# A graph-attention and mixture-of-experts kernel on one core: the expert's second-layer result split straight from its bank, and the last expert finished by halves and by tiles

## The chip, the cores and the metric

The kernel runs on one core of one Trainium2 chip. The time is the device time of one execution in microseconds (us). The kernel before was timed three times beside its profiled execution.

## The reference, cut to what matters

4096 tokens of 256 values go through one attention layer over a 4096 x 4096 adjacency mask, and then through this part, in which token block `e` (two runs of 256 tokens, `m` = 0 and 1) belongs to expert `e` of 8:

```
h = gelu(tok @ fc1_w[e].T + fc1_b[e])        # 512 x 256 -> 512 x 1024
y = h @ fc2_w[e].T + fc2_b[e]                # 512 x 1024 -> 512 x 256
out = x + gelu(y @ next_w.T + next_b)        # 512 x 256 -> 512 x 256
```

All in float32. `tok` is the block after layer norm, an attention projection and a residual.

## The kernel before, in words

Every matrix product is made of three matmuls in a fast float32 format: an operand `a` is kept as a high part `a_hi` (a copy rounded to that format) and a low part `a_lo = a - a_hi`, and the product is hi*hi + hi*lo + lo*hi (`split_product`, lines 48 to 55). Each operand that is computed on the chip so costs one operation for its high part, mostly on ScalarE (ACT), and one subtraction for its low part, on VectorE (DVE) or GpSimd (POOL).

The attention takes the first 840 us or so. Then come the 8 experts, about 35 us each, with the instructions of each engine written out by hand in a fixed order; semaphores join the engines. In expert `e`:

- TensorE (PE), `expert` (line 1649): for each of 8 hidden blocks `j` the first layer (`first_layer`, 6 matmuls of 512 columns into one of two banks, `mb_ps` or `mt_ps`), and two blocks behind it the second layer (`second_layer`, line 1599: for each half `k` of the 256 outputs 3 matmuls of 512 columns that add to the bank `y_ps[k]`; the profile calls these banks `u_ps`). At j = 1 and j = 3 it makes the last layer of the expert before (`last_layer`, line 1611, once for each run `m`: 12 matmuls of 256 columns into bank `kept_ps`). In between it projects, turns and attends the tokens of block `e+1` (`project`, `turn_normed`, `turn_first`, `attend`; 256-column matmuls into the `s_ps` banks). It ends with the second layer of j = 5, 6 and 7, each with both halves.
- ACT, `expert` (line 1333): gelu and `h_hi` for each `j`; `e_hi`, the high part of the weights of the next expert; parts of the next tokens. At the end (lines 1366 to 1375) two operations `yf[k] = y_ps[k] + b2` and then two copies `y_hi[k]` of `yf[k]`.
- DVE, `expert` (line 1046): `h_lo` for each `j`, and for the next block combine, residual, moments, `normalise` (line 979, `xn` and `xf`) and `nT_lo`, which `attend` waits for; at the end `y_lo[k] = yf[k] - y_hi[k]` (line 1085). `last_bias` (line 1001) adds `next_b` to each 128-token tile `s` of the last layer's result, giving `zt`.
- POOL: `e_lo`, the low part of the weights, and the output addition `o4 = zg + x1` of all experts but the last.
- SyncE's queue (SPq) issues every DMA; it stores each run's output, 256 KB, with one DMA (`store`, line 478).

After the last expert nothing is left to lie beside the end. PE makes the last layer of both runs (line 1769), run 0 in `kept_ps` and run 1 in `mb_ps`; DVE adds the bias, ACT makes the gelu of a whole run (`last_gelu`, line 1306), DVE adds x of a whole run (line 1220), and two DMAs store.

Of the kernel before, what the change touches and what calls it, by code (L numbers as in the profile page):

```python
# [4 lines left out]
fp32 = mybir.dt.float32  # L5
fp32r = mybir.dt.float32r
uint8 = mybir.dt.uint8
ALU = mybir.AluOpType
# [4 lines left out]
P = 128  # L13
# [44 lines left out]
def gnn_moe_kernel(nc, x, mx, mxT, adj, wlqT, wlkT, wgkT, wgqT, wgv, bgv, wes, wlv, blv, wev, bev,  # L58
# [15 lines left out]
    with ctx:  # L74
# [284 lines left out]
        def centred_in(t):  # L359

            y = t - LAG + AHEAD
            if y < LAST:
# [44 lines left out]
        h_lo = spent("h_lo", [P, HR, CH], fp32r)  # L407
        yf = spent("yf", [P, KD, CH])

# [21 lines left out]
             "nthi_ready", "ntlo_ready", "att_done", "xft_done", "xaf_ready", "xa_ready", "xthi_ready", "xtlo_ready"))  # L431
        (fc1_done, gelu_done, hhi_ready, hlo_ready, y_half_done, fc2_done, y_ready, yhi_ready, ylo_ready, z_done, zt_ready, zg_ready,
         o_ready, x1_saved, x1_moved) = (sem(n) for n in (
             "fc1_done", "gelu_done", "hhi_ready", "hlo_ready", "y_half_done", "fc2_done", "y_ready", "yhi_ready", "ylo_ready",
             "z_done", "zt_ready", "zg_ready", "o_ready", "x1_saved", "x1_moved"))

        def last_layer_bank(e, m):

            return h_ps[0] if e == E - 1 and m == 1 else zp_ps

        with nc.Block() as block:
            @block.sync
            def _(sp):
# [28 lines left out]
                def load_tokens(n):  # L472

                    wait(sp, x1_ready, 2 * n)
                    load_results(n)
                    load_inputs(n)

                def store(e):
# [162 lines left out]
                for e in range(E + 1):  # L641
                    if e + 2 < E:
                        load_tokens(e + 2)
                    if e > 0:
                        store(e - 1)
                    if e < E:
                        sp.wait_ge(x1_saved, 16 * e + 16)
                        if e == 0:
                            sp.wait_ge(kt_ready, 4 * BLOCKS)
                            sp.dma_start(kt_dram[BLOCKS - 1], kt_out[:, :, :]).then_inc(kt_stored, 16)  # L650
                            sp.wait_ge(kt_stored, 16 * BLOCKS)
                            sp.wait_ge(u_stored, 32 * BLOCKS)
                        wait(sp, o_ready, 2 * e)
                        sp.dma_start(x1_here[:, :, :], x1_mid[:, :, :]).then_inc(x1_moved, 16)
                    if e + 1 < E:
                        save(e + 1)
                    if e + 2 < E:
                        for i in range(4):
                            load_weights(e + 2, i)
# [3 lines left out]
                for m in range(2):  # L663
                    sp.wait_ge(out_stored[m], 16 * E)

# [168 lines left out]
            def _(dve):  # L834
# [166 lines left out]
                def last_bias(e, m):  # L1001
                    dve.wait_ge(z_done, 2 * e + m + 1)
                    if e == m == 0:
                        dve.wait_ge(w_late, 48)
                    wait(dve, zg_ready, 2 * e + m - 1)
                    for s in range(2):
                        nc.vector.tensor_tensor(zt[:, m, s], last_layer_bank(e, m)[:, s * D:(s + 1) * D], nextb_b[:, :], ALU.add).then_inc(zt_ready, 1)

# [37 lines left out]
                def expert(e):  # L1046
# [36 lines left out]
                    for k in range(KD):  # L1083
                        dve.wait_ge(yhi_ready, 2 * e + k + 1)
                        low(y_lo[:, k], yf[:, k], y_hi[:, k], ylo_ready)

# [129 lines left out]
                for m in range(2):  # L1216
                    dve.wait_ge(zg_ready, 2 * (E - 1) + m + 1)
                    dve.wait_ge(out_stored[m], 16 * (E - 1))
                    dve.wait_ge(x1_moved, 16 * E)
                    nc.vector.tensor_tensor(o4[:, m], zg[:, m], x1_here[:, 2 * m:2 * m + 2], ALU.add).then_inc(o_ready, 1)  # L1220

            @block.scalar
            def _(act):
# [74 lines left out]
                def high_input(n, q):  # L1298
# [5 lines left out]
                    high(xT_hi[:, n % 2, :, qs], (ap_ps, vp_ps)[q][:, :].rearrange("p (k c) -> p k c", k=KD), xthi_ready)  # L1304

                def last_gelu(e, m):
                    act.wait_ge(zt_ready, 4 * e + 2 * m + 2)
                    wait(act, o_ready, 2 * e + m - 1)
                    nc.scalar.activation(zg[:, m], zt[:, m], ACT.Gelu).then_inc(zg_ready, 1)
# [23 lines left out]
                def expert(e):  # L1333
                    n = e + 1
                    for j in range(HB):
# [28 lines left out]
                        if e == 0 and j == 6:  # L1364
                            scaled_rows(BLOCKS - 1)
                    for k in range(KD):
                        if k == 0:
                            act.wait_ge(y_half_done, e + 1)
                        else:
                            act.wait_ge(fc2_done, 8 * e + 8)  # L1370
                        nc.scalar.activation(yf[:, k], y_ps[k][:, :], ACT.Identity, bias=b2_c[:, 2 * e + k:2 * e + k + 1]).then_inc(y_ready, 1)
                    wait(act, z_done, 2 * e)
                    for k in range(KD):
                        act.wait_ge(y_ready, 2 * e + k + 1)
                        high(y_hi[:, k], yf[:, k], yhi_ready)

# [82 lines left out]
                for m in range(2):  # L1459
                    last_gelu(E - 1, m)  # L1460

            @block.tensor
            def _(pe):
# [134 lines left out]

                def second_layer(e, j):
                    pe.wait_ge(hlo_ready, 8 * e + j + 1)  # L1600
                    if j == 0:
                        wait(pe, y_ready, 2 * e)
                    for k in range(KD):
                        ks = slice(D + k * P, D + (k + 1) * P)
                        last = split_product(nc, y_ps[k][:, :], [(e_hi[:, j, ks], e_lo[:, j, ks])],
                                             [(h_hi[:, j % HR], h_lo[:, j % HR])], start=j == 0, stop=j == HB - 1)
                        if j == HB - 1 and k == 0:
                            last.then_inc(y_half_done, 1)
                    last.then_inc(fc2_done, 1)

                def last_layer(e, m):
                    if m == 0:
                        pe.wait_ge(ylo_ready, 2 * e + 2)
                    if e == m == 0:
                        pe.wait_ge(w_late, 48)
                    bank = last_layer_bank(e, m)
                    if bank is zp_ps:
                        wait(pe, zt_ready, 4 * e + 2 * m)
                    for s in range(2):
                        ts = slice((2 * m + s) * P, (2 * m + s + 1) * P)  # L1620
                        last = split_product(nc, bank[:, s * D:(s + 1) * D],
                                             [(y_hi[:, k, ts], y_lo[:, k, ts]) for k in range(KD)],
                                             parts(w_hi, w_lo, WNEXT, slice(None)))
# [25 lines left out]
                def expert(e):  # L1649
                    n = e + 1  # L1650
                    for j in range(HB):
# [7 lines left out]
                        if n < E:  # L1659
# [12 lines left out]
                            if j == 6:  # L1672
                                attend(n, 1)
                                turn_first(n, 1)
                    for j in range(HB - 3, HB):
                        second_layer(e, j)

# [89 lines left out]
                for e in range(E):  # L1767
                    expert(e)
                for m in range(2):
                    last_layer(E - 1, m)  # L1770

# [35 lines left out]
```

## Time and profile before

| | us |
|---|---|
| median of 3 runs | 1114.46 (1113.06 to 1114.56) |
| the profiled execution's own time | 1113.44 |
| its span, first to last instruction | 1111.6 |
| PE busy in it | 1058.7 (95%) |
| DVE busy | 855.8 (77%) |
| POOL busy | 713.7 (64%) |
| ACT busy | 558.1 (50%) |
| mean granted TensorE clock | 0.983 |

The span is what the trace covers; 1.8 us of the execution's time lie outside it. In the trace a matmul's line gives its start and duration; matmuls are pipelined, so that the next one starts before the end of the last. The granted clock is a share of 2.4 GHz: 1.00 is the upper level and 0.50 is 1.2 GHz. In the timelines "x2" is two instructions merged into one line, with the time from the start of the first to the end of the second.

### The profile page before, as it was taken

The numbers are of one execution on the slowest core, as the hardware profiler recorded it, in microseconds if no ns is written. First come the engines' busy times: TensorE is split into PE (matmuls) and PEld (weight loads), VectorE is DVE, ScalarE is ACT, GpSimd is POOL, SyncE is SP. The second block draws the span as 40 slices with busy tenths as digits, with TensorE's granted clock in tenths as the row PEclk, the third lists the DMA queues.
The fourth block names the chain that finished last, engine by engine and source line by source line (L and its number), as shares of the span: only waits on it lengthen the run. The fifth ranks groups of instructions, "written<-read, shape, count | busy, mean of one in ns | idle before, by whom it ended". The sixth has DMA issues, their size and how long they took to land.

```text
span 1111.6 us, 15940 instructions
## 1 busy us (share of the span) xinstructions
PE 1058.7 (95%) x5060; PEld 882.6 (79%) x5060; DVE 855.8 (77%) x1523; ACT 558.1 (50%) x994; POOL 713.7 (64%) x713
## 2 busy tenths in 40 slices
PE   6877899999999999999999999998898999999997
PEld 4755688888888888888888888877786888888886
DVE  5768988788888878878979878887885775577642
ACT  5544144444444445444444444456666466755573
POOL 5656586687777777768768677677583455554550
PEclk8998999999999999999999999998999999999998
DMA  8694543443453444444435434359735636654421
GB/s 269 206 336 144 186 133 125 141 161 129 156 166 124 147 165 143 139 146 158 151 133 171 137 128 162 128 182 349 265 122 187 229 122 238 228 190 163 160 76 57
DMA packets 102086, 187.70 MB, mean 169 GB/s; under 512 B 10226, under 2 KB 41843, under 8 KB 101747
## 3 DMA queue, kind: packets, MB, share of 16 engines
q1 hardware_dynamic: 102002, 186.69, 49.4%
q8 instruction: 40, 0.66, 0.2%
q14 instruction: 44, 0.35, 0.1%
HBM read 147.29 MB, written 30.98 MB: 160 GB/s over the span
## 4 chain that ended last, share of the span: by engine, by line
PE 81%; DVE 7%; issue 4%; ACT 3%; DMA 3%; POOL 2%; SPq 1%; DVEq 0%; ACTq 0%; POOLq 0%
PE u_ps L1488 20%; PE s_ps L52 11%; PE s_ps L54 11%; PE s_ps L53 11%; PE u_ps L1495 10%; PE u_ps L54 2%; PE u_ps L52 2%; PE u_ps L53 2%; DMA v_scratch<-vst 1%; PE mb_ps L52 1%; PE mb_ps L54 1%; PE mb_ps L53 1%; PE s_ps L1552 1%; PE mt_ps L53 1%; PE mt_ps L52 1%
## 5 line engine op out<-in xcount | busy, mean ns | idle before, releaser
L681 POOL TENSOR_TENSOR p_lo<-p_all,p_hi 128x512 fp32r<-128x512 f32 x224 | 295.0, 1317 | 158.2 <-PE u_ps L1495 94.8
L1228 ACT ACTIVATE p_hi<-scores 128x512 fp32r<-128x512 f32 x224 | 141.6, 632 | 337.4 <-DVE scores L841 337.2
L855 DVE TENSOR_TENSOR scores<-s_ps,bias 128x512 f32<-128x512 f32 x256 | 175.8, 687 | 96.3 <-PE s_ps L54 85.0
L1488 PE MATMUL u_ps<-p_hi,v_in 128*128 128x512 f32 x896 | 241.0, 391 | 0.0
L52 PE MATMUL s_ps<-q_hi,lnT_hi 128*128 128x512 f32 x512 | 203.4, 397 | 10.4 <-DVE scores L855 8.4
L54 PE MATMUL s_ps<-q_hi,lnT_lo 128*128 128x512 f32 x512 | 201.1, 393 | 0.0
L53 PE MATMUL s_ps<-q_lo,lnT_hi 128*128 128x512 f32 x512 | 201.1, 393 | 0.0
L1488 PEld LDWEIGHTS u_ps<-p_hi,v_in 128*128 128x128 f32 x896 | 167.2, 188 | 34.0
L673 POOL TENSOR_SCALAR bias<-adj 128x512 f32<-128x512 uint8 x256 | 164.5, 644 | 13.1 <-DVE scores L855 13.1
L841 DVE TENSOR_TENSOR scores<-scores,mb_ps 128x512 f32<-128x512 f32 x256 | 171.8, 677 | 0.8 <-PE mb_ps L1514 0.8
L869 DVE TENSOR_TENSOR kept_ps<-kept_ps,scores 128x512 f32<-128x512 f32 x232 | 162.3, 699 | 8.0
L1495 PE MATMUL u_ps<-p_lo,v_in 128*128 128x512 f32 x448 | 138.1, 389 | 0.2 <-POOL p_lo L681 0.2
L1234 ACT ACTIVATE p_all<-scores 128x512 f32<-128x512 f32 x224 | 138.0, 616 | 0.0
L707 POOL TENSOR_TENSOR e_lo<-raw,e_hi 128x512 fp32r<-128x512 f32 x64 | 84.4, 1321 | 78.4 <-ACT e_hi L1260 78.4
L52 PEld LDWEIGHTS s_ps<-q_hi,lnT_hi 128*128 128x128 f32 x512 | 97.1, 190 | 32.8 <-DVE scores L855 10.5
L54 PEld LDWEIGHTS s_ps<-q_hi,lnT_lo 128*128 128x128 f32 x512 | 97.1, 190 | 20.7
L53 PEld LDWEIGHTS s_ps<-q_lo,lnT_hi 128*128 128x128 f32 x512 | 97.2, 190 | 19.6
L1495 PEld LDWEIGHTS u_ps<-p_lo,v_in 128*128 128x128 f32 x448 | 84.0, 188 | 18.2 <-POOL p_lo L681 0.6
L52 PE MATMUL u_ps<-h_hi,e_hi 128*128 128x512 f32 x128 | 50.0, 390 | 1.3 <-DVE h_lo L931 1.3
L54 PE MATMUL u_ps<-h_hi,e_lo 128*128 128x512 f32 x128 | 49.9, 389 | 0.0
L53 PE MATMUL u_ps<-h_lo,e_hi 128*128 128x512 f32 x128 | 49.8, 389 | 0.0
L681 POOL TENSOR_TENSOR low_scores<-scores,p_late 128x512 fp32r<-128x512 f32 x23 | 31.1, 1363 | 22.6 <-ACT scores L1234 22.5
(207 smaller groups left out, 1814.2 us busy)
## 6 DMA issues: line engine op xcount, KB each, us to landing
v_in<-v_scratch SPq DMA_DIRECT2D x118, 512.0 KB, 3.7
adj<-in_adj SPq DMA_DIRECT2D x64, 256.0 KB, 3.8
raw<-in_wffn SPq DMA_DIRECT2D x32, 512.0 KB, 4.9
v_scratch<-vst SPq DMA_DIRECT2D x8, 1024.0 KB, 5.9
mx<-in_mx SPq DMA_DIRECT2D x18, 256.0 KB, 6.9
xg<-in_x SPq DMA_DIRECT2D x8, 512.0 KB, 5.8
mg_raw<-in_mxT SPq DMA_DIRECT2D x16, 256.0 KB, 4.1
uhi_scratch<-uT_high SPq DMA_DIRECT2D x8, 512.0 KB, 2.7
```

Of the source, the lines that this page charges most:

```text
L52: nc.tensor.matmul(out, l_hi, r_hi, start=start and k == 0, stop=False)
L53: nc.tensor.matmul(out, l_hi, r_lo, start=False, stop=False)
L54: last = nc.tensor.matmul(out, l_lo, r_hi, start=False, stop=stop and k == n - 1)
L673: nc.gpsimd.tensor_scalar(bias[:, t % 2], adj8[:, t // 4 % 2, t % 4 * CH:(t % 4 + 1) * CH], -MASKED, MASKED, ALU.mult, ALU.add).then_inc(b ...
L681: nc.gpsimd.tensor_tensor(out=low_part(y), in0=whole_part(y), in1=high_part(y).bitcast(fp32), op=ALU.subtract).then_inc(plo_ready, 1)
L841: nc.vector.tensor_tensor(scores[:, y % SLOTS], scores[:, y % SLOTS], mb_ps[:, :], ALU.subtract).then_inc(centred, 1)
L855: nc.vector.tensor_tensor(scores[:, t % SLOTS], s_ps[t % 3][:, :], bias[:, t % 2], ALU.add).then_inc(masked, 1)
L869: nc.vector.tensor_tensor(top_keys[:, :] if k == LASTS else kept_ps[:, :], kept_ps[:, :], scores[:, t % SLOTS], ALU.max).then_inc(kept, 1)
L1228: nc.scalar.activation(high_part(y), scores[:, y % SLOTS], ACT.Exp, scale=SCALE).then_inc(phi_ready, 1)
L1234: nc.scalar.activation(whole_part(y), scores[:, y % SLOTS], ACT.Exp, scale=SCALE).then_inc(pall_ready, 1)
L1488: nc.tensor.matmul(u_ps[d][:, :], values[:, x % 2, at:at + P], high_part(x), start=k == 0 and part == 0, stop=False)
L1495: last = nc.tensor.matmul(u_ps[d][:, :], values[:, x % 2, d * P:(d + 1) * P], low_part(x), start=False, stop=k == LASTS)
```

## The change

In every expert, `yf` is dropped. ACT writes `y_hi[k] = y_ps[k] + b2` from the bank with the bias, rounded to the fast format, in one operation; DVE makes `y_lo[k] = (y_ps[k] + b2) - y_hi[k]` in one `scalar_tensor_tensor` that reads the bank. The banks are so free for the next expert's second layer when `ylo_ready` says so, and ACT's wait for the last layer before (`z_done`) now stands ahead of its reading of the banks.

In the last expert, PE makes the second layer of j = 6 and 7 first for half 0 and then for half 1, and the last layer by halves: all four tiles' contribution of half 0, in four banks (`quarter_banks`), then that of half 1, tile by tile. The bias, the gelu, the addition of x and the store are each made per tile of 128 tokens, so that there are 4 gelus of 256 columns in place of 2 of 512, 4 additions in place of 2, and 4 stores of 128 KB in place of 2 of 256 KB.

```diff
-def last_layer_bank(e, m):
-    return h_ps[0] if e == E - 1 and m == 1 else zp_ps
+quarter_banks = [xt_ps, vp_ps, ap_ps, zp_ps]
+def last_layer_bank(e, m, s):
+    return quarter_banks[2 * m + s][:, 0:D] if e == E - 1 else zp_ps[:, s * D:(s + 1) * D]
...
+        def store_last():
+            for m in range(2):
+                for s in range(2):
+                    sp.wait_ge(o_ready, 2 * (E - 1) + 2 * m + s + 1)
+                    sp.dma_start(out[bass.ds(m * (N // 2) + (E - 1) * RUN + s * P, P)], o4[:, m, s]).then_inc(out_stored[m], 16)
         def store(e):
...
-            if e > 0:
+            if 0 < e < E:
...
+            if e == E:
+                store_last()
             if e < E:
...
         for m in range(2):
-            sp.wait_ge(out_stored[m], 16 * E)
+            sp.wait_ge(out_stored[m], 16 * E + 16)
...
         def last_bias(e, m):
-            dve.wait_ge(z_done, 2 * e + m + 1)
+            if e < E - 1:
+                dve.wait_ge(z_done, 2 * e + m + 1)
             if e == m == 0:
...
             for s in range(2):
-                nc.vector.tensor_tensor(zt[:, m, s], last_layer_bank(e, m)[:, s * D:(s + 1) * D], nextb_b[:, :], ALU.add).then_inc(zt_ready, 1)
+                if e == E - 1:
+                    dve.wait_ge(z_done, 2 * e + 2 * m + s + 1)
+                nc.vector.tensor_tensor(zt[:, m, s], last_layer_bank(e, m, s), nextb_b[:, :], ALU.add).then_inc(zt_ready, 1)
         def beside(i):
...
                 dve.wait_ge(yhi_ready, 2 * e + k + 1)
-                low(y_lo[:, k], yf[:, k], y_hi[:, k], ylo_ready)
+                nc.vector.scalar_tensor_tensor(out=y_lo[:, k], in0=y_ps[k][:, :], scalar=b2_c[:, 2 * e + k:2 * e + k + 1],
+                                               in1=y_hi[:, k].bitcast(fp32), op0=ALU.add, op1=ALU.subtract).then_inc(ylo_ready, 1)
         def first_moments(g):
...
         for m in range(2):
-            dve.wait_ge(zg_ready, 2 * (E - 1) + m + 1)
             dve.wait_ge(out_stored[m], 16 * (E - 1))
             dve.wait_ge(x1_moved, 16 * E)
-            nc.vector.tensor_tensor(o4[:, m], zg[:, m], x1_here[:, 2 * m:2 * m + 2], ALU.add).then_inc(o_ready, 1)
+            for s in range(2):
+                dve.wait_ge(zg_ready, 2 * (E - 1) + 2 * m + s + 1)
+                nc.vector.tensor_tensor(o4[:, m, s], zg[:, m, s], x1_here[:, 2 * m + s], ALU.add).then_inc(o_ready, 1)
...
+        def last_gelus(m):
+            for s in range(2):
+                act.wait_ge(zt_ready, 4 * (E - 1) + 2 * m + s + 1)
+                nc.scalar.activation(zg[:, m, s], zt[:, m, s], ACT.Gelu).then_inc(zg_ready, 1)
         def last_gelu(e, m):
...
+            wait(act, z_done, 2 * e)
             for k in range(KD):
...
                     act.wait_ge(fc2_done, 8 * e + 8)
-                nc.scalar.activation(yf[:, k], y_ps[k][:, :], ACT.Identity, bias=b2_c[:, 2 * e + k:2 * e + k + 1]).then_inc(y_ready, 1)
-            wait(act, z_done, 2 * e)
-            for k in range(KD):
-                act.wait_ge(y_ready, 2 * e + k + 1)
-                high(y_hi[:, k], yf[:, k], yhi_ready)
+                nc.scalar.activation(y_hi[:, k], y_ps[k][:, :], ACT.Identity, bias=b2_c[:, 2 * e + k:2 * e + k + 1]).then_inc(yhi_ready, 1)
         def normalise(g):
...
         for m in range(2):
-            last_gelu(E - 1, m)
+            act.wait_ge(o_ready, 2 * (E - 1))
+            last_gelus(m)
...
-        def second_layer(e, j):
+        def second_layer(e, j, halves=range(KD)):
             pe.wait_ge(hlo_ready, 8 * e + j + 1)
             if j == 0:
-                wait(pe, y_ready, 2 * e)
-            for k in range(KD):
+                wait(pe, ylo_ready, 2 * e)
+            for k in halves:
                 ks = slice(D + k * P, D + (k + 1) * P)
...
                     last.then_inc(y_half_done, 1)
-            last.then_inc(fc2_done, 1)
+                if k == KD - 1:
+                    last.then_inc(fc2_done, 1)
+        def final_layer(k):
+            pe.wait_ge(ylo_ready, 2 * (E - 1) + k + 1)
+            for m in range(2):
+                for s in range(2):
+                    ts = slice((2 * m + s) * P, (2 * m + s + 1) * P)
+                    last = split_product(nc, quarter_banks[2 * m + s][:, 0:D], [(y_hi[:, k, ts], y_lo[:, k, ts])],
+                                         [(w_hi[:, WNEXT, k], w_lo[:, WNEXT, k])], start=k == 0, stop=k == KD - 1)
+                    if k == KD - 1:
+                        last.then_inc(z_done, 1)
         def last_layer(e, m):
...
                 pe.wait_ge(w_late, 48)
-            bank = last_layer_bank(e, m)
-            if bank is zp_ps:
-                wait(pe, zt_ready, 4 * e + 2 * m)
+            wait(pe, zt_ready, 4 * e + 2 * m)
             for s in range(2):
...
-                last = split_product(nc, bank[:, s * D:(s + 1) * D],
+                last = split_product(nc, last_layer_bank(e, m, s),
...
-            for j in range(HB - 3, HB):
-                second_layer(e, j)
+            if n < E:
+                for j in range(HB - 3, HB):
+                    second_layer(e, j)
+            else:
+                second_layer(e, HB - 3)
+                second_layer(e, HB - 2, [0])
+                second_layer(e, HB - 1, [0])
+                second_layer(e, HB - 2, [1])
+                second_layer(e, HB - 1, [1])
         def fold(out, done):
...
-        for m in range(2):
-            last_layer(E - 1, m)
+        for k in range(KD):
+            final_layer(k)
 def kernel(**inputs):
```

## Rows read from the trace of the kernel before

**Rows 1.** Windows: stretch, length, busy us per engine, PEclk, DMA share, GB/s.

```profile
900.00:1100.00 200.00, 198.69 (x1149) 175.04 (x1148) 126.16 (x255) 123.43 (x219) 94.64 (x89) 1.00 0.46 158
```

**Rows 2.** Waits of PE, 840 to 1112: releaser, us, times, longest.

```profile
PE s_ps L52 <- DVE nT_lo L931: 3.2, 2, 2.1
PE kept_ps L52 <- DVE y_lo L931: 2.6, 1, 2.6
PE mb_ps L52 <- issue: 1.6, 1, 1.6
```

**Rows 3.** Timeline, ends of experts 1 and 6: start, us, what, [idle].

```profile
898.65 1.14 ACT L1260 ACTIVATE y_hi<-yf 128x512 fp32r<-128x512 f32 x2
899.00 0.39 PE L54 MATMUL mb_ps<-xT_hi,e_lo 128*128 128x512 f32 x1
899.70 0.65 ACT L1338 ACTIVATE mb_ps<-mb_ps,b_c 128x512 f32<-128x512 f32 x1
...
1076.46 0.19 PEld L52 LDWEIGHTS kept_ps<-w_hi,y_hi 128*128 128x128 f32 x1 [0.33 <-DVE y_lo L931]
```

**Rows 4.** Timeline of experts 1 and 2, tokens normalised and attended.

```profile
877.87 1.71 DVE L979 TENSOR_SCALAR xf<-x_next,cmv,crstd 128x256 f32<-128x256 f32 x2
877.95 1.49 POOL L707 TENSOR_TENSOR e_lo<-raw,e_hi 128x512 fp32r<-128x512 f32 x1 [0.47 <-ACT e_hi L1260]
...
913.48 1.70 DVE L979 TENSOR_SCALAR xn<-x_next,cmv,crstd 128x256 f32<-128x256 f32 x2
915.11 0.73 DVE L979 TENSOR_SCALAR xf<-x_next,cmv,crstd 128x256 f32<-128x256 f32 x2
917.02 0.68 DVE L931 TENSOR_TENSOR nT_lo<-s_ps,nT_hi 128x512 fp32r<-128x512 f32 x1
918.32 0.28 PE L52 MATMUL s_ps<-nT_hi,w_hi 128*128 128x256 f32 x1
919.63 0.28 PE L54 MATMUL s_ps<-nT_hi,w_lo 128*128 128x256 f32 x1
```

**Rows 5.** Windows: the ten microseconds round the wait for nT_lo in expert 1.

```profile
880.00:890.00 10.00, 8.50 (x38) 7.53 (x39) 4.72 (x9) 4.53 (x8) 3.00 (x3) 0.83 1.01 362
```

**Rows 6.** Timeline of the tail, h_lo to the last matmul.

```profile
1095.98 0.69 DVE L931 TENSOR_TENSOR h_lo<-mt_ps,h_hi 128x512 fp32r<-128x512 f32 x1 [2.03 <-ACT h_hi L1260]
1096.49 0.39 PE L52 MATMUL u_ps<-h_hi,e_hi 128*128 128x512 f32 x1
1097.62 0.39 PE L54 MATMUL u_ps<-h_hi,e_lo 128*128 128x512 f32 x1
1098.05 1.37 ACT L1371 ACTIVATE yf<-u_ps,b_c 128x512 f32<-128x512 f32 x2 [2.10 <-PE u_ps L54]
1099.96 1.29 DVE L931 TENSOR_TENSOR y_lo<-yf,y_hi 128x512 fp32r<-128x512 f32 x2 [3.30 <-ACT y_hi L1260]
1101.31 0.58 PE L52 MATMUL kept_ps<-w_hi,y_hi 128*128 128x256 f32 x1 [2.62 <-DVE y_lo L931]
1106.39 0.41 PE L54 MATMUL mb_ps<-w_hi,y_lo 128*128 128x256 f32 x1
```

**Rows 7.** Groups by line and form, 850 to 1112: busy us, mean ns.

```profile
L947 DVE SCALAR_TENSOR_TENSOR comb<-s_ps,coef,kt 128x256 f32<-128x256 f32 x24 | 11.4, 475 | 0.0
```

**Rows 8.** Timeline of the tail, from the last matmul on.

```profile
1106.84 0.76 DVE L1007 TENSOR_TENSOR zt<-mb_ps,nextb_b 128x256 f32<-128x256 f32 x2 [1.80 <-PE mb_ps L54]
1107.51 1.47 DVE L1220 TENSOR_TENSOR o<-zg,x_here 128x512 f32<-128x512 f32 x2
1107.63 0.63 ACT L1309 ACTIVATE zg<-zt 128x512 f32<-128x512 f32 x1 [1.93 <-DVE zt L1007]
```

**Rows 9.** Windows: the last layer of the last expert.

```profile
1101.40:1106.80 5.40, 5.40 (x24) 5.11 (x24) 0.76 (x2) 0.63 (x1) 0.00 (x0) 0.50 0.00 0
```

**Rows 10.** Output DMA issues: ns min/median/max, first and last start; landing.

```profile
L481 SPq DMA_DIRECT2D result<-o x16: 372/384/640, 883.7 to 1109.0; - x16
DMA to landing us min/median/max: 2.1/2.4/8.2
```

More of the change, by code:

```diff
@@ L407, in gnn_moe_kernel @@
         h_lo = spent("h_lo", [P, HR, CH], fp32r)
-        yf = spent("yf", [P, KD, CH])
         flow = region(flow_at, uT_at)
@@ L431, in gnn_moe_kernel @@
              "nthi_ready", "ntlo_ready", "att_done", "xft_done", "xaf_ready", "xa_ready", "xthi_ready", "xtlo_ready"))
-        (fc1_done, gelu_done, hhi_ready, hlo_ready, y_half_done, fc2_done, y_ready, yhi_ready, ylo_ready, z_done, zt_ready, zg_ready,
+        (fc1_done, gelu_done, hhi_ready, hlo_ready, y_half_done, fc2_done, yhi_ready, ylo_ready, z_done, zt_ready, zg_ready,
          o_ready, x1_saved, x1_moved) = (sem(n) for n in (
-             "fc1_done", "gelu_done", "hhi_ready", "hlo_ready", "y_half_done", "fc2_done", "y_ready", "yhi_ready", "ylo_ready",
+             "fc1_done", "gelu_done", "hhi_ready", "hlo_ready", "y_half_done", "fc2_done", "yhi_ready", "ylo_ready",
              "z_done", "zt_ready", "zg_ready", "o_ready", "x1_saved", "x1_moved"))
-        def last_layer_bank(e, m):
-            return h_ps[0] if e == E - 1 and m == 1 else zp_ps
+        quarter_banks = [xt_ps, vp_ps, ap_ps, zp_ps]
+        def last_layer_bank(e, m, s):
+            return quarter_banks[2 * m + s][:, 0:D] if e == E - 1 else zp_ps[:, s * D:(s + 1) * D]
         with nc.Block() as block:
```

## The prediction, as put on record before the result was known

> **What bounds the kernel now.** The first question is which engine sets the pace where the change works, so the windows come first: over 200 us of the experts PE is busy for 198.69 us, at a granted clock of 1.00 [rows 1]. ACT, from which the change takes work, is busy for 123.43 us of these and DVE for 126.16. The second view is the list of PE's waits over all the experts and the tail [rows 2]: 3.2 us in two waits for `nT_lo`, 1.6 us in one at the end of expert 0, 2.6 us in one for `y_lo`, and nothing else above 1.3 us. So PE sets the time from expert 2 to expert 6, and a shorter operation on ACT is worth only what PE waits for it. The third view is the timeline of the places where the change touches: an expert's end, twice, and the tail.
>
> **Part 1: the split of y in experts 0 to 6.** Removed: two ACT copies per expert, which take 1.14 us as a pair; added: DVE's `y_lo` reads the bank and adds the bias. At the end of expert 1 ACT works at `y_hi` until 899.79, and the next gelu, whose bank was made by the matmul that starts at 899.00 and ends at 899.39, starts at 899.70 [rows 3]. After the change ACT is free earlier, so the gelu starts at 899.43, some 0.27 us earlier. Nobody on PE waits for it: PE has 24 matmuls of the projections to do next. What PE does wait for is `y_lo` in expert 7, which has no projections: the row of 1076.46 shows a weight load idle for 0.33 us before it. As the matmul ahead of it had still to end, I count 0.1 us. The same value stands for all seven ends: gain 0.1 us, with bounds 0 and 0.33.
> A wait is added in form only: the second layer's first block now waits for `ylo_ready`, but the last layer of the expert before, ahead of it in PE's order, waits for the same count already. ACT's earlier wait for `z_done` is for matmuls made at j = 3, four blocks earlier. At the end of expert 0 PE waited 1.6 us for `xT_lo`, which DVE makes before `y_lo`; this stays.
>
> **What else could shift.** DVE is full from the gelu on until `nT_lo`. In expert 2 it ends `nT_lo` at 917.70 and PE wants it at 918.32, a slack of 0.6 us. In expert 1 the slack is gone: `xf`, which takes 0.73 us for its two in expert 2, takes 1.71 us while POOL makes `e_lo` beside it [rows 4], and PE waits 2.1 us and then has its clock lowered: the ten microseconds from 880 show 0.83, so 1.7 us of full clock are lost [rows 5]. Such an event costs 3.8 us. In experts 2 to 6 the change moves DVE's chain forward by 0.27 us at most, and POOL's `e_lo` that follows ACT with it, so the slack grows or stays: cost 0, bounds 0 and 3.8 for one such event. Expert 1's own follows DVE work that the change doesn't touch, and stays.
>
> **Part 2: the tail, step by step, on the clock of the trace [rows 6].**
> *Matmuls of the second layer.* From 1096.49 to 1097.62 five starts pass, 0.226 us each. Before, j = 7 starts at 1097.17; its half 0 now comes three matmuls earlier, at 1096.49, but `h_lo` of j = 7 ends at 1096.67, and DVE to PE takes 0.06 (`y_lo` ends at 1101.25, the matmul starts at 1101.31). So half 0 of j = 7 starts at 1096.73: a new wait of 0.24 us with the six matmuls of half 1 and everything behind them. Its last matmul starts at 1097.18.
> *Half 0.* Before, that matmul started at 1097.62 and ACT at 1098.05, so 0.43 later; now ACT starts at 1097.61. One operation with bias takes 0.69 us (1.37 for two): `y_hi[0]` is there at 1098.30, and DVE starts at 1098.35. The trace has no `scalar_tensor_tensor` of 512 columns that reads a bank; a plain subtraction takes 0.69, and one of 256 columns takes 475 ns [rows 7] where the plain addition of that size takes about 0.42, half of the 0.76 us pair with its overlap [rows 8]. Bounds 0.69 and 0.95 (two of 256); I take 0.75, the plain one and the difference of 0.06, since the column count and not the operator makes the time. `y_lo[0]` ends at 1099.10, PE can start at 1099.16.
> *Half 1.* Its six matmuls start from 1097.41 on, the last at 1098.55, and end at 1098.94. `y_hi[1]` 1098.98 to 1099.67, `y_lo[1]` 1099.72 to 1100.47, PE may go on at 1100.53.
> *The last layer.* Before, its 24 matmuls start after 2.6 us without a matmul, and at a granted clock of 0.50 [rows 9]: from 1101.31 to 1106.39, 0.22 us each. In expert 2, at 1.00, eleven starts of the same size take 1.31 us, 0.12 each [rows 4]. Now PE's gaps are 0.24 and 0.22 us. The trace has a gap of 1.6 us at the end of expert 0, and PE ran on at full clock behind it; so I take 0.12 us. Half 0: 1099.16 to 1100.60, which covers `y_lo[1]`. Half 1 starts at 1100.60; its tiles' last matmuls start at 1100.84 and then every 0.36 us until 1101.92, and the last ends at 1102.20.
> *Behind PE.* DVE follows by 0.04 (1106.80 to 1106.84). The four `zt` keep up with 0.36 each, since a pair takes 0.76: the last runs from 1102.24 to 1102.65. A gelu of 512 columns takes 0.63 [rows 8], one of 256 lies between 0.31 and 0.63; the last then ends between 1102.99 and 1103.31. DVE makes `o4` of tiles 0, 1, 2 meanwhile, from 1102.60 on, at 0.35 each (the pitch of the `zt`); tile 3 starts at 1103.65, with its gelu done at either bound, and ends at 1104.06. Before, the last `o4` ended at 1108.98. This is 4.9 us.
> *A rule weighed here.* The rows show two 256-column additions in 0.76 us and one of 512 in 0.69: the halves cost 0.07 us. The Trainium skill, page "VectorE: DVE Perf Modes", section "The TRN2 errata — SBUF-src ops pay a fixed extra latency per instruction", speaks against small tiles: each instruction pays a latency of its own, and tiles of 512 elements and more are advised. By it the four additions would be done at 0.42 each, without overlap, and the end comes 0.2 us later than I have it.
> *Stores.* The last issue before was at 1109.0 and the span ended at 1111.6, so 2.6 us; an issue takes 0.38, the landing 2.1 at least [rows 10]. Now four issues follow one another. At 0.35 between tiles and about 0.47 for an issue with its wait, the last one starts at 1104.41 and not at 1104.08. A landing of half the bytes is shorter by 0 to 0.4, I take 0.2: end at 1106.8. Bounds: 1106.2 and 1107.4.
> The page "DMA: Bandwidth & Descriptors" of the Trainium skill, section "Rules for kernel authors", advises to coalesce small transfers, since each pays some 2 us whatever its size; what that would do if these were paid one after another is the second rival below.
>
> **Sum.** 1111.6 - 1106.8 = 4.8 us in the tail, 0.1 at the ends of the experts: the span becomes 1106.7, and with the 1.8 us outside it the profiled execution's 1113.44 becomes 1108.6. The median of the runs, 1114.46, is 1.0 above that execution and would become 1109.6; of the four executions two lie near each value. I predict 1109.1 between them. The kernel's own scatter makes 0.2%, or 2.2 us, about the least change that can be told from none.
>
> **The rivals.**
> *The clock stays low.* If the granted clock falls in the last layer in spite of the short gaps, its 24 matmuls take 0.22 instead of 0.12 us. For: it stood at 0.50 there before. Against: then PE had been idle for 2.6 us. Half 0 then ends at 1101.7, half 1 at 1104.5: 2.3 us back, 1111.4.
> *The stores are paid one after another.* Two more stores than before at 2.1 us each are 4.2 us: 1113.3, no change. For: four issues within 1.5 us from one queue. Against: the two of before were issued within 0.8 us and the second was not late.
> *Slower: the collision of expert 1 comes in others.* If the 0.27 us by which ACT runs ahead makes POOL's `e_lo` fall on `xf` in experts 2 to 6, each costs 3.8 us. Place: line 979 beside line 707. From the second such expert on the tail's gain is gone; all five cost 19 us and give 1128. Against: `e_lo` there waits for an ACT operation behind PE's turning, which doesn't move.
> *The copies gave more.* If ACT's 1.1 us per expert were on the path after all, 7.7 us more would be won and the time were 1101.4. Against: PE's 198.69 of 200.
>
> **How the numbers follow.** Forecast 0.72; clock low 0.10; stores in turn 0.05, and as much for other ways in which the tail's gain comes to less than 2.2 us; collisions 0.05, two or more; more than forecast 0.03. Faster: 0.72 + 0.10 + 0.03 = 0.85; same 0.10; slower 0.05. The range: the likeliest's own is 1107.9 (the tail ends at 1106.2, against the lower executions) to 1110.2 (at 1107.4, against the upper); it is widened to 1107.0 below and, to take in the low clock, to 1112.0 above.
>
> **What would show it.** After the change: no `yf`; PE's wait before the last layer not 2.6 us but two waits of about 0.2; the granted clock 1.00 until the last matmul, whose 24 take 0.12 us each; the last `o4` some 5.1 us after the last matmul of the second layer ends, where it was 10.3; and PE's waits for `nT_lo` two of 3.2 us together, as before. The prediction is wrong if the granted clock is 0.50 in the last layer, if the span behind the last `o4` is over 3.5 us, or if new waits of PE for `nT_lo` appear.

## The result, and the profile after

| | before | after |
|---|---|---|
| median of 5 runs (us) | 1114.56 (1113.06 to 1117.61) | 1109.95 (1109.3 to 1111.55) |
| ratio, 95% interval | | 0.996 (0.9942 to 0.9978) |
| profiled execution / its span | 1113.44 / 1111.6 | 1111.53 / 1109.7 |
| start of expert 0 (last copy of `u_ps` by ACT) | 825.06 | 828.03 |
| from there to the end of the last `h_lo` | 271.61 | 271.28 |
| the tail: from there to the end of the span | 14.93 | 10.39 |

The kernel is 4.6 us faster by the medians, 0.4%, where 1109.1 was predicted. The two profiled executions differ by only 1.9 us, and the lower half of the table says why: the one after came 2.97 us later to expert 0, in a part that the change doesn't touch; the experts gave back 0.33 and the tail 4.54 us. So the tail is read from one fixed point, the end of the last `h_lo` (1096.67 before, 1099.31 after), and not from the span. The span is recorded to 0.1 us, so a tail is known to about 0.05 us.

PE's waits from expert 0 on, after the change; columns as in [rows 2]:

```profile
PE s_ps L52 <- DVE nT_lo L940: 3.3, 2, 2.1
PE mb_ps L52 <- issue: 1.6, 1, 1.6
PE u_ps L52 <- DVE h_lo L940: 1.3, 1, 1.3
PE s_ps L52 <- DVE y_lo L1097: 0.3, 1, 0.3
```

The wait of 2.6 us of [rows 2] is gone, 0.3 us is left of it, and the others stand as they did. The end of expert 1, by the timeline:

```profile
900.22 1.31 ACT L1391 ACTIVATE y_hi<-u_ps,b_c 128x512 fp32r<-128x512 f32 x2 [0.87 <-PE u_ps L54]
901.78 0.39 PE L54 MATMUL mb_ps<-xT_hi,e_lo 128*128 128x512 f32 x1
902.20 0.66 ACT L1357 ACTIVATE mb_ps<-mb_ps,b_c 128x512 f32<-128x512 f32 x1 [0.67 <-PE mb_ps L54]
```

Where in [rows 3] the gelu came 0.31 us behind the end of its matmul, it now follows at 0.03 and ACT is idle for 0.67 us before it. The tail:

```profile
1098.62 0.69 DVE L940 TENSOR_TENSOR h_lo<-mt_ps,h_hi 128x512 fp32r<-128x512 f32 x1 [2.03 <-ACT h_hi L1274]
1098.91 0.39 PE L54 MATMUL u_ps<-h_hi,e_lo 128*128 128x512 f32 x1
1099.37 0.50 PE L52 MATMUL u_ps<-h_hi,e_hi 128*128 128x512 f32 x1
1099.71 0.39 PE L53 MATMUL u_ps<-h_lo,e_hi 128*128 128x512 f32 x1
...
1100.43 0.69 ACT L1391 ACTIVATE y_hi<-u_ps,b_c 128x512 fp32r<-128x512 f32 x1 [1.84 <-PE u_ps L54]
...
1101.15 0.75 DVE L1097 SCALAR_TENSOR_TENSOR y_lo<-u_ps,b_c,y_hi 128x512 fp32r<-128x512 f32 x1 [1.84 <-ACT y_hi L1391]
1101.32 0.39 PE L54 MATMUL u_ps<-h_hi,e_lo 128*128 128x512 f32 x1
...
1101.96 0.39 PE L52 MATMUL s_ps<-w_hi,y_hi 128*128 128x256 f32 x1 [0.25 <-DVE y_lo L1097]
1102.18 0.28 PE L53 MATMUL s_ps<-w_lo,y_hi 128*128 128x256 f32 x1
...
1104.82 0.28 PE L54 MATMUL kept_ps<-w_hi,y_lo 128*128 128x256 f32 x1
1105.19 0.41 DVE L1019 TENSOR_TENSOR zt<-kept_ps,nextb_b 128x256 f32<-128x256 f32 x1
1105.52 1.42 DVE L1234 TENSOR_TENSOR o<-zg,x_here 128x256 f32<-128x256 f32 x4
1105.96 1.81 SPq L483 DMA_DIRECT2D result<-o  x4
```

The reader is to see three things. The half 0 of j = 7 waits for `h_lo`: it starts at 1099.37, 0.46 us after the start before it, where the starts elsewhere are 0.23 apart. `y_hi` and `y_lo` of half 0 lie beside PE's half 1. And PE is idle for 0.25 us before the last layer, where [rows 6] had 2.62. The clock in the last layer, against 0.50 in [rows 9]:

```profile
1101.90:1104.90 3.00, 2.94 (x24) 2.93 (x24) 1.53 (x5) 0.79 (x2) 0.00 (x0) 1.00 0.02 5
```

### The profile page after: what moved, and what is told of

Its sections match the earlier page's. It is cut to its first block, busy times and chain, and to the rows that moved or that the text cites. A ratio compares the mean times of both kernels' runs of the same rounds, so it can differ in the third digit from the quotient of the medians.

```text
span 1109.7 us, 15929 instructions
## 1 busy us (share of the span) xinstructions
PE 1058.0 (95%) x5060; PEld 881.7 (79%) x5060; DVE 856.5 (77%) x1525; ACT 550.3 (50%) x980; POOL 714.2 (64%) x713
## 4 chain that ended last, share of the span: by engine, by line
PE 81%; DVE 7%; issue 4%; DMA 3%; ACT 3%; POOL 2%; SPq 1%; DVEq 0%; ACTq 0%; POOLq 0%
PE u_ps L1505 20%; PE s_ps L52 11%; PE s_ps L54 11%; PE s_ps L53 11%; PE u_ps L1512 10%; PE u_ps L52 2%; PE u_ps L54 2%; PE u_ps L53 2%; PE mb_ps L52 1%; DMA v_scratch<-vst 1%; PE mb_ps L53 1%; PE mb_ps L54 1%; PE mt_ps L52 1%; PE mt_ps L53 1%; PE mt_ps L54 1%
```

## The experiments

All tails below are from the end of the last `h_lo` to the end of the span of the profiled execution. The times of single executions lie up to 10 us apart, so where a kernel was run once, only its trace is used.

**1. The kernel before again** (`r_before`, unchanged).

> The kernel before once more, unchanged. It tells how much two executions differ where nothing was changed. The profiled execution after the change is 2.6 us late at its last h_lo and still 1.9 us shorter over its span. Theory: the 2.6 us come from the attention and what is loaded before it, not from the change; then this run's own times, too, lie up to 2 us apart, the start of expert 0 (the last copy of u_ps, at 825.06 us before and 828.03 after) moves between executions, and the stretch from there to the last h_lo keeps its 270.9 us and the tail behind it its 14.9 us. Rival: the change has slowed the attention; then the start of expert 0 is at 825.1 here, as before.

Ratio 1.0002 (0.998 to 1.0025). 31 executions of the kernel before on that chip went from 1110.6 to 1119.1 us, 10 of this one from 1111.1 to 1120.3. Expert 0 began at 827.97, the stretch after it took 271.65 us, so the later start is no work of the change. (The expectation counts this stretch to the start of the last `h_lo`, 0.69 us before its end.) But the tail was 13.88 us, not 14.93. The first and the last matmul of the last layer here, and then the window over it, as in [rows 9]:

```profile
1104.27 0.58 PE L52 MATMUL kept_ps<-w_hi,y_hi 128*128 128x256 f32 x1 [2.62 <-DVE y_lo L931]
...
1108.41 0.28 PE L54 MATMUL mb_ps<-w_hi,y_lo 128*128 128x256 f32 x1
```

```profile
1104.40:1108.60 4.20, 4.20 (x24) 4.08 (x24) 0.76 (x2) 0.58 (x1) 0.00 (x0) 0.67 0.01 4
```

The first takes 0.58 us, as in [rows 6]; the last takes 0.28 and not 0.41: in this execution the clock came back to 1.00 within the last layer, its 24 matmuls took 4.1 us from first to last start and not 5.1. The wait is the same, its price in clock is not. So the expected 14.9 us for the tail was missed.

**2. The split alone in experts 0 to 6** (`e_split06`), the edit in short:

```diff
-    yf[:, k] = y_ps[k] + b2 ; y_hi[:, k] = yf[:, k] ; y_lo[:, k] = yf[:, k] - y_hi[:, k]
+    if e < E - 1:  y_hi[:, k] = y_ps[k] + b2 ; y_lo[:, k] = (y_ps[k] + b2) - y_hi[:, k]
+    else:          as before
```

> Only the split of y from the bank in experts 0 to 6; the last expert and the tail as before. Theory: PE waits for none of these operations; the stretch from the start of expert 0 to the last h_lo goes from 270.9 to 270.6 us, the tail stays at 14.9 us, the time is 0 to 0.4 us lower and can't be told from none. Rival, the removed copies were on the path: 1.1 us per expert, 7 to 8 us in all.

Ratio 1.0006 (0.9987 to 1.0025), tail 14.06 us: nothing that can be told from none. From expert 0 to the last `h_lo` it took 269.67 us, 2.0 less than in `r_before`, where 0.3 was expected. This is not the split: PE's waits are the same, 2.1 us for `nT_lo` among them, but the clock did not fall behind that wait. The window over the wait and what follows, in `r_before`:

```profile
880.00:892.00 12.00, 9.90 (x45) 8.24 (x44) 7.48 (x13) 5.90 (x11) 4.48 (x5) 0.86 0.90 309
```

and in `e_split06`:

```profile
880.00:892.00 12.00, 9.87 (x60) 8.49 (x59) 6.51 (x11) 6.01 (x11) 6.43 (x6) 1.00 0.92 325
```

PE is busy for as long in both (9.90 and 9.87 us), at a granted clock of 0.86 and of 1.00: 12 us x 0.14 = 1.7 us of full clock, in which the second kernel made 60 matmuls and the first 45. Nor did the split keep the clock up: the kernel after makes these experts in the same way, and there the clock fell behind the same wait.

What the split itself brings is seen where PE would wait for `y_lo`, at the passage from expert 6 to expert 7. From the last `h_lo` of expert 6 to the fifth of expert 7 the three traces without the split (`before`, `r_before`, `e_busy`) took 16.70 or 16.71 us, and the eleven with it 16.51 to 16.53: 0.18 us. It arises at the first matmul of the last layer, which waits for `y_lo`: that one starts 0.30 us behind the start before it in `before` and 0.23 in `after`, and the one behind it follows at 0.22 and at 0.11. What else differs by some 0.1 us between executions is not the split's.

**3. The split in all 8 experts** (`e_split`): the same edit without the `else`.

> The split of y from the bank in all 8 experts; the tail's order, runs and stores as before. y_lo of half 1 is there 1.1 us earlier, so that PE is idle for about 1.6 us before the last layer and not for 2.6. Theory, the clock falls only behind the longer gap (it stayed at 1.00 behind gaps of 1.25 and 1.6 us at the end of expert 0): last layer at a granted clock of 1.00 and 0.12 us a matmul, the tail from 14.9 to 11.6 us. Rival, the clock falls at this place whatever the gap: 0.50, 0.22 us a matmul, the tail at 13.8 us.

Ratio 0.9986 (0.9968 to 1.0003), tail 11.60 us, as the theory had it. Timeline of its tail:

```profile
1102.13 0.38 PE L52 MATMUL kept_ps<-w_hi,y_hi 128*128 128x256 f32 x1 [1.60 <-DVE y_lo L1085]
1102.35 0.28 PE L53 MATMUL kept_ps<-w_lo,y_hi 128*128 128x256 f32 x1
...
1104.98 0.28 PE L54 MATMUL mb_ps<-w_hi,y_lo 128*128 128x256 f32 x1
1105.30 0.76 DVE L1007 TENSOR_TENSOR zt<-mb_ps,nextb_b 128x256 f32<-128x256 f32 x2 [0.68 <-PE mb_ps L54]
```

The gap is 1.60 us, the matmuls follow at 0.12 us and take 0.28 each to the end: full clock.

**4. The kernel before with the gap filled** (`e_busy`).

```diff
+    for i in range(11):
+        nc.tensor.matmul(xt_ps[:, :], e_hi[:, HB - 1, D:D + P], h_hi[:, HR - 1], start=True, stop=True)
     for m in range(2):
         last_layer(E - 1, m)
```

> The kernel before, with 11 matmuls of 512 columns put between the second and the last layer of the last expert; they write a bank that nobody reads and fill the 2.6 us in which PE waits for y_lo. Theory, the idle time lowers the clock: the last layer's 24 matmuls run at 1.00, 0.12 us each and not 0.22, and the tail is 2.2 us shorter, 12.7 us, with nothing else changed. Rival, the short matmuls of the last layer or the end of the kernel lower it: it stays at 0.50 and the tail at 14.9 us.

Tail 12.62 us; ratio 0.9994 (0.9976 to 1.0013), within which 1.3 to 2.3 us can't be seen. Timeline:

```profile
1099.75 2.65 PE L1770 MATMUL s_ps<-h_hi,e_hi 128*128 128x512 f32 x11
1102.54 0.39 PE L52 MATMUL kept_ps<-w_hi,y_hi 128*128 128x256 f32 x1
1102.76 0.28 PE L53 MATMUL kept_ps<-w_lo,y_hi 128*128 128x256 f32 x1
```

With PE at work through the gap, the last layer starts at the same place behind `h_lo` (4.66 us, against 4.64 before) and runs at full clock. So it was the idle gap, and not the kind of work or the end of the kernel, that lowered the clock; one execution shows this.

**5. Halves on PE, runs behind it** (`e_halves`): the kernel after with, in short,

```diff
-    dve.wait_ge(z_done, 2 * e + 2 * m + s + 1)         # each tile
+    dve.wait_ge(z_done, 2 * e + 2 * m + 2)             # each run
-    last_gelus(m), o4[:, m, s] = ..., store_last()
+    last_gelu(E - 1, m), o4[:, m] = ..., store(E - 1)
```

> The kernel after, with PE's order by halves, but behind PE everything per run as before: two additions of the bias when the run is done, one gelu of 512 columns, one o4 of 512, two stores. Theory: the order of PE and its clock bring nearly all of the tail's 3.5 to 4.5 us, the work by tiles little: from the last matmul's end 0.76 + 0.63 + 0.69 us and 2.6 to the end of the span, so the tail, 10.4 us after the change, is 10.6 to 10.8 us here. Rival, the tiles bring a good part: 11.5 us or more.

Tail 10.82 us: 0.43 more than after, 0.53 more than in the repetition of the kernel after (experiment 8). Bias, gelu, addition and store by tiles bring about that much together.

**6. Tiles behind PE, no halves on it** (`e_tiles`): the kernel after, with `second_layer(e, j)` for both halves of j = 5, 6, 7 and then each tile of the last layer with both halves.

> The kernel after, with the order of PE as before (both halves of each j, then each tile of the last layer with both halves) and the bias, gelu, addition and store by tiles. Theory: as with the split alone, PE is idle for 1.6 us before the last layer and its tail was 11.6 us; the tiles take 0.2 us off: 11.4 us, at a clock of 1.00. Rival, the tiles bring a good part of the gain: 10.8 us or less.

Tail 11.28 us; gap 1.61 us, clock 1.00. Against `e_split` the tiles bring 0.32 us, against the kernel after the halves are missing with 0.89. (This one execution took 1118.24 us; its later start, at 830.66, and its experts made that, not its tail: from expert 0 to the last `h_lo` it took 274.26 us, with a wait of 3.1 us for `nT_lo` and one of 1.1 us for `xn` in expert 1.)

**7. Two stores** (`e_stores2`): the kernel after, `store_last` with one DMA of 256 KB per run once both its tiles are there.

> The kernel after, with two stores of 256 KB in place of four of 128 KB. After the change the fourth issue starts 0.45 us behind the last o4, since the issues follow each other at 0.47 us. Theory: with two stores the last issue follows o4 at once, but lands later by the larger size: from the last o4 to the end of the span 2.6 us in place of 2.76, the tail 10.2 to 10.4 us. Rival, small stores are the dearer ones by their number: 9.9 us or less.

Tail 10.38 us against 10.39. With two stores the last issue starts 0.02 us behind the last `o4`, and the span ends 2.74 us after that issue; with four it starts 0.38 us behind (the expectation has 0.45), and the span ends 2.38 us after it. The later issue and the shorter landing cancel: four stores cost nothing and bring nothing.

**8. The kernel after again** (`r_after`, unchanged, 5 rounds).

> The kernel after, unchanged, in more rounds, since one execution of the kernel before lies anywhere from 1110.6 to 1119.1 us. The tails of the profiled executions (from the end of the last h_lo to the end of the span) were 14.9 and 13.9 us before and 10.4 after. Theory: the change brings 3.5 to 4.5 us in the tail and 0 to 0.3 elsewhere, so a ratio of 0.9962 to 0.9968; the tail is 10.4 us again. Rival, it brings or costs something in the attention or the experts too: a ratio outside 0.995 to 0.998.

Ratio 0.9964 (0.9945 to 0.9983), median 1111.54 against 1116.22; tail 10.29 us.

**9. The kernel after with a gap** (`e_gap2`), in short:

```diff
     dve.wait_ge(yhi_ready, 2 * e + k + 1)
+    if e == E - 1 and k == 0:
+        three additions of 512 columns, xn + xn into xf and res
```

> The kernel after, with three additions of 512 columns on DVE ahead of y_lo of half 0 in the last expert, 2.07 us, so that PE is idle for 2.3 us before the last layer and not for 0.25. Theory, a gap of over 2 us can lower the clock: the tail is longer by the 2.07 us and by 1.2 to 2.6 us of lowered clock in the last layer (24 matmuls at 0.22 us in part or all), 13.6 to 15 us in place of 10.4. Rival, the clock stays and only the gap is paid: 12.5 us.

The rival had it: the tail is 12.10 us, the gap 2.04 us and the clock 1.00 throughout; only the gap is paid. So a gap of 2.04 us is none that must lower the clock.

**10. The operations on `kt_out` moved** (`e_rows`). They stood on DVE between `h_lo` of j = 7 and `xT_lo` in expert 0.

```diff
     if n < E and j == 7:
         attended(n, 1)
+    if e == 0 and j == 7:
+        extra_rows(BLOCKS - 1)
     dve.wait_ge(hhi_ready, 8 * e + j + 1)
     low(h_lo[:, j % HR], h_ps[j % 2][:, :], h_hi[:, j % HR], hlo_ready)
...
-    if e == 0 and j == 7:
-        extra_rows(BLOCKS - 1)
```

> The kernel after, with DVE's four operations on kt_out at the end of expert 0 moved from behind h_lo of j = 7 to ahead of it, into a stretch in which DVE waits 2.9 us for h_hi. Theory: DVE makes xT_lo right behind h_lo and PE's wait of 1.6 us for it at the end of expert 0 goes; the wait of 2.1 us for nT_lo in expert 1 stays, since DVE's chain up to it moves by the same amount. From the start of expert 0 to the last h_lo 269.7 us in place of 271.3. Rival, the wait moves on to nT_lo and the stretch stays at 271.3.

269.14 us from expert 0 to the last `h_lo`, near the 269.7 expected, but by another way. PE's waits:

```profile
PE u_ps L52 <- DVE h_lo L940: 3.4, 1, 3.4
PE s_ps L52 <- DVE nT_lo L940: 1.2, 1, 1.2
```

The wait of 1.6 us for `xT_lo` is gone and one for `h_lo` has grown from 1.3 to 3.4 us, because the four operations, which follow ACT's one by one, took 4.5 us there and not 2.7. In return the waits for `nT_lo` shrank from 3.3 to 1.2 us. In sum the waits fell from 6.5 to 4.9 us with the 0.3 for `y_lo`. The clock fell once in either kernel, for 1.7 us of full clock: behind the wait for `nT_lo` after the change, behind that for `h_lo` here. The waits so make 1.6 of the 2.1 us by which the stretch is shorter; the rest is not explained.

**11. Three edits at once** (`e_best`): that move; `last_bias(e - 1, 1)` behind `low_normed(n, 0)` at j = 4; and

```diff
+    for m in range(2):
+        act.wait_ge(o_ready, 2 * (E - 1) + 2 * m + 2)
+        act.dma_start(out[...], o4[:, m, 1]).then_inc(out_stored[m], 16)
```

> The kernel after with three edits: the move of kt_out's operations; in experts 1 to 7 the addition of the bias for run 1 of the last layer put behind nT_lo on DVE and not ahead of it; and the stores of tiles 1 and 3 issued by ACT. Theory: 1.6 us from the first, 0.7 us of the 2.1 us wait for nT_lo in expert 1 from the second, with a clock that then falls less often behind it (0 to 1.7 us), and 0.4 us from the third, since the last store needn't wait for SPq. In all 2.7 to 4.4 us below the kernel after, a ratio of 0.992 to 0.9945 to the kernel before; the tail 10.0 us. Rival, the earlier operations wait for PE elsewhere and nothing or less than 1 us comes of them.

Median 1110.39 against 1111.54 of the kernel after on the same chip, ratio to before 0.9957 (0.9937 to 0.9977). So neither the 2.7 to 4.4 us below the kernel after nor the ratio of 0.992 to 0.9945 came; the medians lie 1.15 us apart. The tail is 10.06 us, 0.33 less than after, which is the store: from the last `o4` to the end of the span it takes 2.43 us and not 2.76. PE's waits sum to 4.6 us, 3.3 of them for `h_lo` in expert 0, behind which the clock fell (3.4 us lost between 858 and 866): from expert 0 to the last `h_lo` 270.35 us. The intervals of the two ratios overlap: this kernel is not shown to beat the kernel after.

**12. The move the other way** (`e_best2`): `extra_rows` behind `xT_lo` of expert 0.

> The kernel of the run before (bias of run 1 behind nT_lo, tiles 1 and 3 stored by ACT), but with kt_out's four operations put behind xT_lo at the end of expert 0, not ahead of h_lo. Ahead of h_lo they took 4.5 us and not 2.7 and held it up, so that PE waited 3.3 us there. Theory: behind xT_lo they are off PE's path: the wait for h_lo is 1.3 us again, that for xT_lo (1.6 us) stays away, that for nT_lo is 1.2 us or less; from the start of expert 0 to the last h_lo 268.5 us at most, 2.8 below the kernel after, and in all 3 us below it, a ratio of 0.9935 to the kernel before. Rival, y_lo of expert 0, which comes 2.7 us later, is late for the next h_lo and takes the gain back: 270 us or more.

The 268.5 us and the ratio of 0.9935 did not come. The rival's number came true, by another mechanism: 270.61 us, tail 9.97, ratio 0.9975 (0.9961 to 0.9989). The wait for `xT_lo` is gone and that for `h_lo` is 1.3, but those for `nT_lo` are 3.6 us, and 1.1 and 0.4 are new. DVE and POOL in expert 1:

```profile
882.42 1.29 POOL L715 TENSOR_TENSOR e_lo<-raw,e_hi 128x512 fp32r<-128x512 f32 x1 [0.37 <-ACT e_hi L1275]
882.44 2.69 DVE L987 TENSOR_SCALAR xf<-x_next,cmv,crstd 128x256 f32<-128x256 f32 x2
```

`xf`, 1.71 us in [rows 4] beside one operation of POOL, takes 2.69 beside two. What PE no longer waited for came back as this collision: its waits sum to 6.7 us, where they were 6.5. In this execution the clock stayed at 1.00 in all experts, behind a wait of 2.42 us for `nT_lo` too.

## Why the prediction was right

*Part 1, experts 0 to 6.* Right. The stretch got shorter by 0.33 us in the profiled pair, where 0.1 was counted, bounds 0 and 0.33. Of this 0.18 us are the split's, by all fourteen traces (experiment 2), and they arise at the place that was named, the `y_lo` that expert 7 waits for: 0.07 as the wait itself, 0.11 as PE's restart behind it, which was not counted. The rest is within the scatter. The gelu at the end of expert 1 moved ahead by 0.28 us, 0.27 was worked out. The slack of DVE's chain held, there are no new waits for `nT_lo`. The rival that the copies were on the path is refuted by experiment 2.

*Part 2, steps.* In us behind the end of the last `h_lo`, worked out and measured:

| step | worked out | measured |
|---|---|---|
| half 0 of j = 7 starts | 0.06 | 0.06 |
| `y_hi[0]` starts | 0.94 | 1.12 |
| last layer starts | 2.49 | 2.65 |
| its last matmul ends | 5.53 | 5.79 |
| last `zt` ends | 5.98 | 6.29 |
| last `o4` ends | 7.39 | 7.63 |
| end of the span | 10.13 | 10.39 |

`y_lo` from the bank takes 0.75 us, the value taken. What was left out is the restart of PE: behind a gap the second matmul starts 0.34 us after the first and not 0.23 (1099.37 and 1099.71), and in the last layer 0.22 and not 0.12 (1101.96 and 1102.18). These twice 0.1 us are most of the 0.26 by which the tail came out too short. The smaller errors nearly cancel: ACT starts 0.49 us behind the start of its last matmul and not 0.43, DVE 0.09 behind the end of the last matmul and not 0.04; the four additions follow each other at 0.33 and not 0.35. The last issue was foreseen 0.35 us behind the last `o4` and came 0.38 behind it, and the span ended 2.38 us after it, where 2.39 was counted. The signs named beforehand hold: the last `o4` ends 5.23 us after the last matmul of the second layer (5.1 foreseen), the span ends 2.76 us behind it, and the waits for `nT_lo` are still two.

*The sum.* The tail brought 4.54 us in the profiled pair, 4.8 was predicted. Against `r_before` and `e_split06`, whose tails were 13.88 and 14.06, it is 3.5 us. The term that is not a constant is the clock: 24 matmuls at 0.22 us were taken as the state of the kernel before, which is true of the one execution read. In two others the clock came back within the layer. The two ratios make 4.5 and 4.0 us; their intervals (2.5 to 6.5 us and 1.9 to 6.1) are too wide to tell a gain of 3.5 from one of 4.5. The mechanism is shown by the traces; that the median came within 0.9 us of the forecast is in part luck, since the clock term was larger in the execution that the forecast was read from than in the two others.

*Where the gain sits*, by the tails: filling PE's gap brings 1.3 to 2.3 us by the clock alone (experiment 4 against the three tails of before); taking the copies out of the chain 1.0 (12.62 to 11.60); the halves 0.8 (to 10.82); the tiles 0.4 (to 10.39); the four stores 0. Each tail but that of the kernel before is of one or two executions; the two of the kernel after are 0.10 us apart.

*The rivals.* The clock did not stay low: 1.00. The stores were not paid in turn: `e_stores2`. The collision of `xf` with `e_lo` came in no new expert after the change; that it is a real way to lose a gain, experiment 12 showed. The Trainium skill's rule on small tiles ("VectorE: DVE Perf Modes", "The TRN2 errata — SBUF-src ops pay a fixed extra latency per instruction") was weighed at 0.2 us; the four additions took 1.42 us together at 0.42 each, so they follow at 0.33 and their overlap hides most of what the rule charges: two of 256 columns take 0.75 us, one of 512 takes 0.69. The Trainium skill's advice to coalesce small transfers ("DMA: Bandwidth & Descriptors", "Rules for kernel authors") was taken to mean a possibly longer tail with four stores than with two; experiment 7 shows none. That section speaks of mostly overhead under 64 KB, and these stores have 128 KB.

Left open: why the clock fell behind a gap of 2.1 us in expert 1 in most executions, and neither behind 2.04 us before the last layer in `e_gap2` nor behind 2.42 us in expert 1 in `e_best2`.

## What to carry to other kernels

At a kernel's end nothing covers a chain from bank to operand, so its length counts in full and so does the clock that PE loses while it waits: first shorten or overlap the chain until PE's gap is small. The same edit in the middle of the kernel, where PE is busy throughout, is worth next to nothing (0.18 us here). When single executions differ by more than the change, measure from a fixed event in the trace to the end, and compare that.

## What the runs showed of the hardware

The price of one and the same gap varies from execution to execution. PE waits 2.1 us for `nT_lo` in expert 1 in ten of the traces. Behind it 1.7 us of full clock are lost in eight (`before`, `after`, `r_before`, `r_after`, `e_busy`, `e_halves`, `e_stores2`, `e_gap2`) and none in two (`e_split06`, `e_split`). A wait of 2.42 us there (`e_best2`), gaps of 1.6 us (end of expert 0, and the last layer in `e_split` and `e_tiles`) and one of 2.04 us (`e_gap2`) left the clock at 1.00. One of 2.62 us lowered it in each of the three executions seen, and so did waits of 3.1 us (`e_tiles`), 3.3 us (`e_best`) and 3.4 us (`e_rows`). In the tails of `before` and `r_before` the clock fell to 0.50 inside the gap, before PE's first matmul; in `r_before` it was back within the last layer, in `before` only behind it.

Summed over windows of 2 us, the falls of the clock took 1.7, 3.4 or 5.1 us each off full clock, and 13 to 21 us in all per profiled execution, most of it in the first 110 us and between 750 and 800. How far this makes the scatter of some 10 us can be read from the span and the mean granted clock recorded for every execution: span x (1 - clock) goes from 11 to 26 us over the 31 executions of the kernel before in experiment 1, and its correlation with the span is 0.56; over the 23 and the 17 beside experiments 8 and 12 it is 0.71 and 0.73. A microsecond of clock lost goes with 0.3 to 0.4 us of span. So the clock explains a third to a half of the variance there; over the 12 executions of the kernel after in experiment 8 it explains none (-0.06). What makes the rest is not known.
